# Expert tiles in a hardware loop; column sums turned in two steps; score units regrouped

## The edit

Attention: the sum over row groups and the turn become two steps. `sum_groups` keeps the 128x32 constant stationary and moves OS (four matmuls into four row groups), ScalarE copies the sum (`copy_sum`), and a single transpose turns it, one step later in the chunk. The units move: none stand beside the shared step (k = 3) any more, two stand behind the first two weighings. Experts: the tiles 4 to 19 run as four turns of a hardware loop over four tiles on TensorE, ScalarE and VectorE, with waits on values computed from the loop's register; GpSimd stays written out. Four row buffers and four fetches ahead take the place of sixteen and eight, and GpSimd issues a tile's next fetch before the scatter.

```diff
-TURN_AFTER = 7
+TURN_AFTER = 8
...
-FETCH = 8
+FETCH = 4
+FULL = SLOT_TILES // FETCH
...
-            return ST[:, (KSTEPS * (n + 1) + 3) % 2, 640:640 + P]
+            return ST[:, (KSTEPS * (n + 1) + 3) % 2, 704:704 + P]
+
+        def summed(n):
+
+            if n == NCH - 1:
+                return SC[:, 1, 0:P]
+            return ST[:, (KSTEPS * (n + 1) + 3) % 2, 576:576 + P]
...
             def fetch(n):
-                if n >= NT:
-                    pool.wait_ge(y_ready, n - NT + 1)
                 pool.indirect_dma_start(
-                    HS[:, n % NT, :], None, rows_dram,
+                    HS[:, n % FETCH, :], None, rows_dram,
                     bass.IndirectOffsetOnAxis(ap=owner[:, n:n + 1].bitcast(U32), axis=0),
                     bounds_check=L - 1, oob_is_err=False).then_inc(fetched[n % FETCH], 16)
 
@@ -692,11 +700,11 @@
                 fetch(n)
             for n in range(SLOT_TILES):
                 pool.wait_ge(y_ready, n + 1)
+                if n + FETCH < SLOT_TILES:
+                    fetch(n + FETCH)
                 pool.indirect_dma_start(
                     out[0], bass.IndirectOffsetOnAxis(ap=owner[:, n:n + 1].bitcast(U32), axis=0), YS[:, n, :], None,
                     bounds_check=L - 1, oob_is_err=False).then_inc(added, 16)
-                if n + FETCH < SLOT_TILES:
-                    fetch(n + FETCH)
...
             def copy_o(n):
                 act.wait_ge(pv_done, 4 * (n + 1))
                 if n >= 1:
+                    act.wait_ge(sum_done, n)
+                nc.scalar.activation(OS[:, :], OP[:, :], ACT.Copy).then_inc(o_copied, 1)
+
+            def copy_sum(n):
+                act.wait_ge(sum_done, n + 1)
+                if n >= 1:
                     act.wait_ge(otr_done, n)
-                nc.scalar.activation(OS[:, :], OP[:, :], ACT.Copy).then_inc(o_copied, 1)
+                nc.scalar.activation(SUMS[:, :], summed(n), ACT.Copy).then_inc(sum_copied, 1)
...
@@ -798,6 +812,8 @@
                 if n >= 1:
                     copy_o(n - 1)
                 weights(n, 2, 3)
+                if n >= 1:
+                    copy_sum(n - 1)
...
+            def squared_relu(m, j):
+                b = j % 2
+                act.wait_ge(up_done, FETCH * m + (j + 1))
+                if not isinstance(m, int) or FETCH * m + j >= 2:
+                    act.wait_ge(down_done, FETCH * m + (j - 1))
                 nc.scalar.activation(RL[:, b, :], SC[:, b, :], ACT.Relu).then_inc(relu_done, 1)
-                act.wait_ge(relu_done, n + 1)
+                act.wait_ge(relu_done, FETCH * m + (j + 1))
                 nc.scalar.activation(R2[:, b, :], RL[:, b, :], ACT.Square).then_inc(sq_done, 1)
...
+            def step(m, j):
+                squared_relu(m, j)
+                if not isinstance(m, int) or FETCH * m + j + 2 < SLOT_TILES:
+                    turned_rows(m, j + 2)
+
+            turned_rows(0, 0)
+            turned_rows(0, 1)
+            for j in range(FETCH):
+                step(0, j)
+            with act.Fori(1, FULL, 1) as m:
+                for j in range(FETCH):
+                    step(m, j)
+            for j in range(SLOT_TILES - FETCH * FULL):
+                step(FULL, j)
...
+            def load_expert(m, j):
+                dve.reg_load(expert_reg[j % 2], TEI[0:1, bass.ds(FETCH * m + j, 1)])
+
+            def take_fc(m, j, e):
+                if not isinstance(m, int) or FETCH * m + j >= 2:
+                    dve.wait_ge(up_done, FETCH * m + (j - 1))
+                v.tensor_copy(WFC[:, j % 2, :], WE[:, bass.ds(e, 1), 0:HD].rearrange("p a c -> p (a c)"))\
...
-            def result(n):
-                dve.wait_ge(down_done, n + 1)
-                v.tensor_tensor(YS[:, n, :], ST[:, n % 2, 0:E], gate[:, 1, :], ALU.mult).then_inc(y_gated, 1)
-                dve.wait_ge(y_gated, n + 1)
-                dve.wait_ge(fetched[n % FETCH], 16 * (n // FETCH + 1))
-                v.tensor_tensor(YS[:, n, :], YS[:, n, :], HS[:, n % NT, E:2 * E], ALU.add).then_inc(y_ready, 1)
-
-            load_expert(0)
-            for n in range(SLOT_TILES):
-                e = dve.snap(expert_reg[n % 2], min_val=0, max_val=NE - 1)
-                take_fc(n, e)
-                if n + 1 < SLOT_TILES:
-                    load_expert(n + 1)
-                take_proj(n, e)
-                if n >= 2:
-                    result(n - 2)
+            def result(m, j):
+                dve.wait_ge(down_done, FETCH * m + (j + 1))
+                y = YS[:, bass.ds(FETCH * m + j, 1), :].rearrange("p a e -> p (a e)")
+                v.tensor_tensor(y, ST[:, j % 2, 0:E], gate[:, 1, :], ALU.mult).then_inc(y_gated, 1)
+                dve.wait_ge(y_gated, FETCH * m + (j + 1))
+                dve.wait_ge(fetched[j % FETCH], 16 * m + 16 * (j // FETCH + 1))
+                v.tensor_tensor(y, y, HS[:, j % FETCH, E:2 * E], ALU.add).then_inc(y_ready, 1)
+
+            def step(m, j):
+                e = dve.snap(expert_reg[j % 2], min_val=0, max_val=NE - 1)
+                take_fc(m, j, e)
+                load_expert(m, j + 1)
+                take_proj(m, j, e)
+                if not isinstance(m, int) or m > 0 or j >= 2:
+                    result(m, j - 2)
+
+            load_expert(0, 0)
+            for j in range(FETCH):
+                step(0, j)
+            with dve.Fori(1, FULL, 1) as m:
+                for j in range(FETCH):
+                    step(m, j)
+            for j in range(SLOT_TILES - FETCH * FULL):
+                step(FULL, j)
             for n in range(SLOT_TILES - 2, SLOT_TILES):
-                result(n)
+                result(FULL, n - FETCH * FULL)
 
...
-            def turn_o(n, tiles):
+            def sum_groups(n):
+
                 pe.wait_ge(o_copied, n + 1)
-                for t in tiles:
-                    last = mm(turned_o(n)[:, 32 * t:32 * t + 32], OS[:, P * t:P * t + P], cc("sum_groups"),
+                if n + 1 < NCH:
+                    pe.wait_ge(exp_done, KSTEPS * (n + 1) + 2)
+                for t in range(4):
+                    last = mm(summed(n)[32 * t:32 * t + 32, :], cc("sum_groups"), OS[:, P * t:P * t + P],
                               start=True, stop=True)
-                if tiles[-1] == 3:
-                    last.then_inc(otr_done, 1)
+                last.then_inc(sum_done, 1)
+
+            def turn_o(n):
+                pe.wait_ge(sum_copied, n + 1)
+                nc.tensor.transpose(turned_o(n), SUMS[:, :], ident).then_inc(otr_done, 1)
...
                     e = 1 - ORDER[units[0]][3] if units else 0
                     if k == 3:
                         scores(n, k, 0, True)
-                        unit()
-                        if n >= 1:
-                            turn_o(n - 1, (0, 1))
-                        unit()
-                        if n >= 1:
-                            turn_o(n - 1, (2, 3))
                         if n in LIST_BESIDE:
+                            pe.wait_ge(sum_copied, n)
                             index_mm(LIST_BESIDE[n])
                         if n - 1 in LIST_BESIDE:
+                            pe.wait_ge(sum_copied, n)
                             row_to_partition(LIST_BESIDE[n - 1])
-                        if n + 1 < NCH:
-                            turn_m(n + 1)
                         continue
                     scores(n, k, e, True)
                     unit()
+                    if k == 4:
+                        if n >= 1:
+                            turn_o(n - 1)
+                        if n + 1 < NCH:
+                            turn_m(n + 1)
                     scores(n, k, 1 - e, False)
                     unit()
                     if k == 1:
                         if n >= 1:
                             weigh(n - 1, (5, 6))
                         unit()
+                        unit()
                     if k == 2 and n % NQ == 1 and n // NQ + 1 < NP:
                         turn_k(n // NQ + 1)
+                    if k == 2 and n >= 1:
+                        sum_groups(n - 1)
                     if k == 4:
                         weigh(n, (0, 1), first=True)
+                        unit()
                         unit()
                     if k == 5:
                         weigh_shared(n)
                 weigh(n, (2, 4))
-                unit()
                 assert not units
             weigh(NCH - 1, (5, 6))
-            turn_o(NCH - 1, (0, 1, 2, 3))
+            sum_groups(NCH - 1)
+            turn_o(NCH - 1)
 
...
+            def down(m, j):
+                b = j % 2
+                pe.wait_ge(proj_ready, FETCH * m + (j + 1))
+                pe.wait_ge(sq_done, FETCH * m + (j + 1))
+                if not isinstance(m, int) or FETCH * m + j >= 2:
+                    pe.wait_ge(y_gated, FETCH * m + (j - 1))
                 for c in range(4):
                     last = mm(ST[:, b, 0:E], R2[:, b, P * c:P * c + P], WPROJ[:, b, P * c:P * c + P],
```

(84 more changed lines are left out.)

## The computation

```python
h = _layernorm(x) * (1 + ca) + sa
# attention: qkv; per head the k_keep = int(2048 * 0.4) keys with the highest router score
w = softmax(where(keep, q @ k.T / sqrt(8), -1e30)); out = w @ v
x = x + ga * out
h = _layernorm(x) * (1 + cb) + sb
# experts: expert_ids = argmax(h @ router_w.T), one expert per token
y = square(relu(h @ expert_fc[e])) @ expert_proj[e].T
x = x + gb * y
```

## Baseline

| | before |
|---|---|
| median of 3 runs | 525.83 us (524.96 to 529.07) |
| profiled execution | 520.9 us, span 519.1 us |
| instructions | 9398 |
| TensorE matmul busy | 435.5 us, 84% |
| VectorE busy | 395.3 us, 76% |
| ScalarE busy | 310.9 us, 60% |
| GpSimd busy | 217.9 us, 42% |
| chain that ended last | TensorE 65%, VectorE 16%, issue 6%, GpSimd 6%, DMA 4% |

### One profiled run, no edit

The page is one execution under the profiler, slowest core; times in us unless marked ns, Lnnn a source line. Parts: engine busy times, 40 slices in busy tenths (PEclk is TensorE's granted clock), DMA queues, the critical chain, the costliest instruction groups (busy, mean ns, idle before and its releaser), DMA issues.

```text
span 519.1 us, 9398 instructions
## 1 busy us (share of the span) xinstructions
PE 435.5 (84%) x3253; PEld 212.1 (41%) x3253; DVE 395.3 (76%) x1063; ACT 310.9 (60%) x457; POOL 217.9 (42%) x301
## 2 busy tenths in 40 slices
PE   3676557679999999999999999999999968079883
PEld 3342532223343343433343343433433327079872
DVE  8788948758888898678979867889889944836641
ACT  2426100357787786568868757778778873057662
POOL 3200377453405357348437634534000400077775
PEclk9978555579999998889999988999999995579998
DMA  8033500630100100010010010010000004022210
GB/s 246 1 121 92 134 7 6 203 131 5 34 2 5 36 4 5 4 35 4 6 35 3 5 35 4 5 21 17 3 2 2 14 10 143 0 72 59 61 35 21
DMA packets 20208, 21.11 MB, mean 41 GB/s; under 512 B 5741, under 2 KB 15793, under 8 KB 20161
## 3 DMA queue, kind: packets, MB, share of 16 engines
q1 hardware_dynamic: 14704, 16.12, 10.4%
q0 software_dynamic: 5168, 4.00, 4.0%
q10 hardware_dynamic: 288, 0.39, 0.2%
HBM read 14.41 MB, written 7.27 MB: 42 GB/s over the span
## 4 chain that ended last, share of the span: by engine, by line
PE 65%; DVE 16%; issue 6%; POOL 6%; DMA 4%; ACT 1%; POOLq 0%; DVEq 0%; ACTq 0%
PE OP L1501 18%; PE ST L1485 12%; PE ST L1461 7%; PE SC L1439 6%; DVE tile_max L1067 5%; POOL G L562 4%; PE SC L1437 4%; PE ST L1631 3%; PE SC L1620 3%; DMA KV<-rows_dram,owner 2%; DVE PR L937 2%; PE OP L1509 2%; DMA G<-kv_dram,idx 1%; PE OP L1586 1%; PE ST L1391 1%
## 5 line engine op out<-in xcount | busy, mean ns | idle before, releaser
L1067 DVE TENSOR_REDUCE tile_max<-SC 128x1 f32<-128x410 f32 (+1 forms) x512 | 270.9, 576 | 56.0 <-PE SC L1437 53.4
L791 ACT ACTIVATE PR<-ST 128x1024 f32<-128x1024 f32 (+1 forms) x224 | 208.3, 961 | 56.4 <-PE ST L1485 55.7
L562 POOL DMA_INDIRECT G<-kv_dram,idx x104 | 107.0, 1028 | 144.7 <-ACT PR L791 85.4
L1501 PE MATMUL OP<-PR,VS 128*32 128x512 f32 x768 | 107.3, 632 | 5.1 <-POOL VS L611 4.8
L1485 PE MATMUL ST<-QS,KT 51*128 51x512 bf16 (+1 forms) x416 | 108.0, 396 | 1.9 <-DMA QS<-MT 1.5
L1437 PE MATMUL SC<-KT,QS 48*128 48x410 bf16 x256 | 79.2, 364 | 1.8 <-ACT KT L757 1.0
L1439 PE MATMUL SC<-KT,QS 48*128 48x409 bf16 x128 | 46.6, 364 | 3.7 <-DVE tile_max L1067 0.3
L1485 PEld LDWEIGHTS ST<-QS,KT 51*128 51x128 bf16 (+1 forms) x416 | 29.0, 96 | 49.5 <-issue 37.5
L686 POOL DMA_INDIRECT KV<-rows_dram,owner x23 | 24.4, 1059 | 50.5 <-DVE owner L1273 43.8
L1441 PE MATMUL SC<-KT,QS 48*128 48x358 bf16 x128 | 43.0, 336 | 0.7 <-DVE tile_max L1067 0.7
L1461 PE MATMUL ST<-C,OS 128*128 128x32 f32 x248 | 38.8, 281 | 0.2
(11 more groups left out here) (257 smaller groups left out, 559.2 us busy)
## 6 DMA issues: line engine op xcount, KB each, us to landing
kv_dram<-KV SPq DMA_DIRECT2D x4, 512.0 KB, 2.9
WE<-in_w_fc SPq DMA_DIRECT2D x1, 2048.0 KB, 8.9
WE<-in_w_proj SPq DMA_DIRECT2D x1, 2048.0 KB, 14.4
G<-kv_dram,idx POOLq DMA_INDIRECT x104, 2.5
q_parts_dram<-QP SPq DMA_DIRECT2D x3, 512.0 KB, 3.7
QS<-q_parts_dram SPq DMA_DIRECT2D x16, 96.0 KB
X<-in_x SPq DMA_DIRECT2D x4, 256.0 KB, 6.2
QS<-q_parts_dram SPq DMA_DIRECT2D x16, 64.0 KB
```

What stands on the lines that cost most here:

```text
L562: pool.indirect_dma_start(G[:, i % 2, slot_of(s), :], None, kv_dram, bass.IndirectOffsetOnAxis(ap=idx[:, i, s:s + 1].bitcast(U32), axis=0) ...
L791: nc.scalar.activation(PR[:, k, 0:cols], ST[:, (KSTEPS * n + k) % 2, 0:cols], ACT.Exp, scale=float(D) ** -0.5).then_inc(exp_done, 1)
L1067: v.tensor_reduce(tile_max[:, n % 2, at_col:at_col + 1], bank(RING_AT["unit", u])[:, 0:410 - f], AX.X, ALU.max).then_inc(s_reduced, 1)
L1501: last = mm(OP[32 * g:32 * g + 32, :], VS[:, i % 2, tile, :], PR[:, k, 512 * e:512 * e + 512], start=first, stop=False, skip_group_check=True)
```

## Timing with the edit

New time over old: 1.0403, so slower.

| | before | after |
|---|---|---|
| median | 524.98 us (10 runs) | 545.75 us (10 runs) |
| ratio | | 1.0403, 95% interval 1.0366 to 1.0441 |
| profiled execution, span | 520.9 us, 519.1 us | 547.36 us, 545.4 us |

The change made the kernel 4.0% slower, about 21 us. The profiled execution of before was one of its shorter ones, so the two spans lie 26 us apart. Medians are over all executions and ratios leave out those over 1.5% above a kernel's fastest, because times go with the mean clock that TensorE was granted: the kernel before, run again beside the experiments, took 520.7 to 524.6 us in the 11 executions at 0.872 to 0.882 of full speed, and 524.3 to 530.1 us in the 21 at 0.854 to 0.869.

What follows compares the result with a forecast made beforehand. TensorE, closely followed by VectorE, was taken to bound attention, and GpSimd's transfers the experts' stage: 525.8 - 12 + 9 = about 523 us; predicted 522 us, range 507 to 538.

Steps and rivals of the forecast that it cites:

- a gain of 12 us in attention: Attention: about 0.5 us a chunk goes, 16 us over 32 chunks; floor and copied-sum wait leave an estimated 12 us.
- a loss of 9 us in the experts' stage: Experts' stage: some 4 us lost waiting for the first finished tile, plus 5 us for the row-buffer cycle and register arithmetic.
- the pause at about 4 us: Experts' start: GpSimd issues four fetches by about 459 us, then waits for the first finished tile at 463.6 us.
- the round at 2.65 us a tile: Experts: turn to result 2.3 us plus a fetch of nearly 3 us, spanning two tiles, close to GpSimd's own pace.
- register arithmetic: Experts' loop: arithmetic before each wait lengthens the row-buffer cycle; an estimated 5 us more for that.
- its way to a slower end: Register waits and branches cost 1 us a tile, 23 us with the start, against 8 us gained: about 541 us; slower 0.30.
- TensorE leads and VectorE follows: Attention, 27 chunks of 10.4 us: VectorE waited 42 us, nearly all for TensorE's units, so TensorE leads, VectorE close behind.
- a floor of 9.6 us: Attention: VectorE's 243 us of maxima and some small work keep a chunk from falling below near 9.6 us.
- TensorE's 16 us: Attention: old turn 1.26 us a chunk becomes sum 0.44 plus transpose 0.33, saving about 0.5 us over 32 chunks.

## Review

### Why the prediction was wrong

The prediction was 522 us, a gain of 12 us in attention against a loss of 9 us in the experts' stage. The kernel took 545.75 us: attention lost about 6 us (the attention part alone measured 1.1% more), and the experts' stage lost about 15.7 us. That stage is the main cause of the slowdown, though the larger part of the forecast's miss is attention: 18 us there, from a gain of 12 to a loss of 6, against 7 us in the stage. The stage's cause is the depth of four row buffers: with eight buffers and the loop kept the kernel took 530.09 us and the stage 61.7 us, as before; with four buffers and no loop it took 545.62 us and 76.6 us.

**The experts: the mechanism was right, one step of the round was left out.** The prediction said that GpSimd, with four fetches ahead, first runs out of work and then waits for a buffer's round. It put the pause at about 4 us and the round at 2.65 us a tile, "close to GpSimd's own pace". The pause was 6.29 us; the prediction's own times, 459 and 463.6 us, are 4.6 us apart and were rounded down. The round was 2.96 us a tile over 22 tiles: the prediction added 2.3 us from turn to result and nearly 3 us from fetch to turn, both about as measured, and counted nothing from a result to the fetch that it allows. That step takes 0.77 us, as between 499.99 and 500.76 us, and more where GpSimd is busy with a scatter. Two tiles share a round, because a turn leads to the result of the tile two before it, so 2.75 + 2.4 + 0.77 = 5.9 us for two, where 5.3 had seemed to match GpSimd's own pace. At that pace, 1.33 us a transfer, the 42 transfers behind the pause take 56 us; they took 66.1 us, from 475.24 us to the end of the last scatter. So the round cost about 10 us and the pause 6: 16 us, not 9. The 5 us that the prediction had beside its 4 us of pause stood for register arithmetic and came from no measured row; that they make up half of the round's cost is luck.

**The loop: expected to cost, it hardly did.** The prediction's 5 us were put down to register arithmetic, and its way to a slower end was a microsecond a tile for register waits and branches. With the loop written out and four buffers kept, the stage was only 0.9 us shorter (76.6 against 77.5 us) and the kernel's median the same (545.62 against 545.75 us). The Trainium skill, "Runtime: NRT & Kernel Launch", section "Instruction fetch mechanics", says that a taken branch whose target is not in the instruction window stalls the engine for a fetch. No stall of a size that matters shows here: 0.9 us is the whole difference that four turns of the loop on three engines made. It can be seen in the step from turn to result, 2.3 us in nearly every tile written out and 2.3, 2.6, 2.3 and 2.4 us in four tiles on end in the loop.

**Attention: the saving was sized rightly, it was counted where it does not lie, and the moved units were not counted at all.** TensorE's part of the sum fell by 0.49 us a chunk, as predicted. The step that failed first was "TensorE leads and VectorE follows", with a chunk of 10.4 us and a floor of 9.6 us: it let 12 of TensorE's 16 us reach the kernel's time. 10.4 us was a mean over chunks that also turn keys or build lists. A clean chunk of the kernel before took 9.48 us, already below that floor, as two copies of OP and the waits of VectorE between them show:

```profile
381.15 0.60 ACT L775 ACTIVATE OS<-OP 128x512 f32<-128x512 f32 x1
381.40 0.58 DVE L1067 TENSOR_REDUCE tile_max<-SC 128x1 f32<-128x410 f32 x1 [0.24 <-PE SC L1437]
...
383.11 2.27 DVE L1067 TENSOR_REDUCE tile_max<-SC 128x1 f32<-128x409 f32 x4
...
385.75 2.55 DVE L1067 TENSOR_REDUCE tile_max<-SC 128x1 f32<-128x409 f32 x5 [0.37 <-PE SC L1437]
...
390.63 0.60 ACT L775 ACTIVATE OS<-OP 128x512 f32<-128x512 f32 x1
```

VectorE worked for all but 0.90 us of this chunk. It waited 0.24 + 0.37 us here and 0.29 us later, each time behind one of the three weighings of about 1.06 us, during which TensorE fills no bank and VectorE empties the three that it has. The two-step sum shortens none of these. It gains only what the old turn's halves had held up between them: four maxima took 2.27 us there and 2.05 us with the two-step sum. So 0.5 us of TensorE's time became 0.19 us of the chunk; with the two-step sum alone a chunk took 9.29 us and the kernel 519.90 us, a gain of about 6 us and not 12.

The second step that failed is one that the prediction does not have: it put the units' new places at nothing. With the units moved and the old turn kept, a chunk took 9.71 us instead of 9.48; moved on top of the two-step sum they cost more, 9.65 instead of 9.29. The changed kernel's clean chunk, read the same way:

```profile
390.05 0.60 ACT L783 ACTIVATE OS<-OP 128x512 f32<-128x512 f32 x1
390.29 0.58 DVE L1093 TENSOR_REDUCE tile_max<-SC 128x1 f32<-128x410 f32 x1 [0.24 <-PE SC L1472]
...
394.32 3.04 DVE L1093 TENSOR_REDUCE tile_max<-SC 128x1 f32<-128x409 f32 x6 [0.66 <-PE SC L1474]
...
399.70 0.60 ACT L783 ACTIVATE OS<-OP 128x512 f32<-128x512 f32 x1
```

The wait behind the second weighing grew from 0.37 to 0.66 us. Between the first two weighings stand six units instead of seven, and TensorE reaches the second weighing 2.89 us after the copy of OP begins instead of 3.22 us; VectorE then has nothing left to take while it runs. With one unit put back between them, beside the shared step, and all else of the attention part kept, that wait was 0.45 us, a chunk 9.33 us, and the kernel 520.07 us at a granted clock of 0.876 to 0.885, instead of 530.58 us at 0.874 to 0.878. With the units moved and the old turn kept, six units also stood there, but that wait stayed at 0.37 us and a new one of 0.35 us came behind the turn: the count alone does not say where VectorE runs dry. What TensorE saved it spent mostly waiting for a free bank, 2.4 us of its 3.0 us idle in the stretch below, where the kernel before has no such wait. Its busy time in a stretch of clean chunks, before and then after (stretch, length, busy us of TensorE, its weight loads, VectorE, ScalarE and GpSimd, granted clock, DMA share, GB/s):

```profile
370.00:410.00 40.00, 39.44 (x309) 14.81 (x308) 36.04 (x83) 31.52 (x43) 5.21 (x6) 1.00 0.01 2
```

```profile
370.00:410.00 40.00, 37.02 (x313) 12.01 (x310) 34.57 (x78) 31.94 (x46) 1.13 (x4) 1.00 0.01 2
```

2.4 us less over some four chunks, and VectorE, which sets the pace, got 1.5 us less done, at the full clock in both.

**What stays open.** The profiled changed kernel reaches its first fetch 10.5 us late, where the medians give attention a loss of 6 us. TensorE's clock accounts for part of this: the kernel before was profiled at a mean granted clock of 0.879, and its 11 executions at 0.872 to 0.882 have a median of 521.9 us, but most of its executions were granted less and took longer. The attention part alone was granted 0.874 to 0.878 and took 530.6 us, so at a like clock attention lost some 9 us, and the experts' stage 15.9. Why the kernel before was mostly granted the lower clock, and the changed kernel hardly ever (0.869 in one of twelve executions, 0.877 to 0.889 in the others), is not shown. Chunks in which lists are built differ between runs of the same attention, and the clock with them: one took 15.88 us in the changed kernel, with a granted clock of 0.51 from 220 to 227 us, near the lower level (1.2 GHz), and 0.62 from 225 to 232 us; with the experts written out the same chunk took 13.56 us, at 0.72 from 220 to 226 us and 0.99 from 225 to 232 us. How much of the 10.5 us such chunks make up was not separated.

A pause of some 2 us before one fetch is not explained either: its buffer was free at 502.62 us and GpSimd had finished its scatter at 503.11 us, but the fetch began at 505.62 us. The run without the loop has one like it at the same fetch, the run with eight buffers none. In both traces that have it, a load on an instruction queue lies 1.1 to 1.6 us before GpSimd falls idle (at 501.5 to 502.0 us here); other such loads in this stage have no pause behind them, and whether this one is the cause was not tested. The pause is part of the 10 us of the round.

### What to carry to other kernels

A prefetch depth is a round trip divided by the tile's pace: add up every step of the buffer's round, the lag from the freeing instruction to the next issue included, see in each engine's program order which tile's work has to come before the buffer is freed, and keep enough buffers that the issuing engine never waits; fewer buffers, taken to make the tiles fit a loop, cost far more here than the loop. When one engine feeds another through a few banks, read the waits of the consumer in one clean period and ask which of them the change shortens: time freed on the feeder elsewhere turns into its own waiting. Work that feeds the consumer belongs ahead of each long block of the feeder; here one unit more between two such blocks took back nearly all that moving the units had cost, with a pair still left behind the first block. A forecast needs a term for every part of a change, also for one that only moves work.

### What the runs showed of the hardware that was not expected

Durations of VectorE's records overlap: a maximum over 410 columns has 576 ns, but four in a row took 2.05 us, 0.51 us each, so a floor from summed durations is too high by about a tenth. A transfer on GpSimd that waits for a result began 0.77 us after that result's end, while transfers that wait for nothing followed each other with a gap of 0.30 us. From the start of a fetch of 128 rows to the turn that waits for them took 2.6 to 3.0 us in most tiles, and 2.2 us in the last three; the Trainium skill, "DMA: Bandwidth & Descriptors", section "Anatomy of one DMA — SWDGE (gpsimd) path", gives a fixed cost of about 2.0 us for a transfer from this engine, of the same order, and the measured number is the one that counts here. Loops over registers, with waits on computed values, cost next to nothing: the stage took 77.5 us with them and 76.6 us without.
